# Up and gate of an FFN by Strassen's seven block products, with the second half's transformed rows kept in DRAM

## The chip, the cores and the metric

The kernel runs on all eight cores of one Trainium2 chip, one program per core. Each core takes 1024 tokens (every fourth token of one of the two sequences) through the whole layer; nothing passes between the cores. The time is device microseconds of the slowest core. TensorE (PE) multiplies into PSUM; VectorE (DVE), ScalarE (ACT) and GpSimd (POOL) work on the results; SyncE (SP) and POOL issue transfers.

## The reference

```python
def _L0_attn_ref(x, Wq, bq, Wk, bk, Wv, bv):        # x: (2, 4096, 2048), 16 heads of 128, 4 groups
    q = jnp.einsum('bse,hed->bhsd', x, Wq) + bq[None, :, None, :]
    ...
    scores = jnp.where(causal[None, None, :, :], -jnp.inf, scores)
    attn = jax.nn.softmax(scores, axis=-1)
    out = jnp.einsum('bhqk,bhkd->bhqd', attn, v)
    return out.transpose(0, 2, 1, 3).reshape(x.shape[0], s, h * d)

def _L0_ffn_ref(input, SU_ug, SU_dp, Wscale_ug, Wscale_dp, W_up, W_gate, W_down):   # INTER = 8192
    x = fwht(x * SU_ug) / SCALE
    x_up = x @ W_up.T * (Wscale_ug[:INTER] * SCALE)
    x_gate = x @ W_gate.T * (Wscale_ug[INTER:] * SCALE)
    x = jax.nn.silu(x_gate) * x_up
    x = fwht(x * SU_dp) / SCALE
    x = x @ W_down.T * (Wscale_dp * SCALE)
    return x.reshape(input.shape)

x = _layernorm(x + _L0_attn_ref(x, ...), axis=-1)
x = _layernorm(x + _L0_ffn_ref(x, ...), axis=-1)
```

`fwht` is the Walsh-Hadamard transform over the last axis. The part that the change touches is `x_up`, `x_gate`, their gated product and the first half of the second `fwht`.

## The kernel before, in words

The program is written out instruction by instruction: each engine's order is the order of the code, and `p.w` makes an engine wait for a count that another engine, or a transfer, has reached. It runs through keys and values of the whole sequence, then 32 attention steps with the query projections, the first normalization and the first `fwht` woven in, then up and gate, then the second `fwht`'s other half with the down projection, then the last normalization.

**Up and gate.** The 8192 features are 64 tiles of 128 (`IC`), the 2048 inputs 16 tiles of 128 (`KC`), the 1024 tokens two halves of 512 (`HT`). The transformed inputs of half `hf` lie in SBUF as `t2[hf]`. A unit is one feature tile and one half: 16 matmuls of 128x128 by 128x512 for up into bank `k`, one Hadamard matmul, 16 for gate into bank `2 + k`, with `k` alternating. ACT applies SiLU to the gate bank (L849), DVE multiplies it with the up bank into `av` (L853). One unit later the Hadamard matmul (`stage1`, `h128`) transforms that `av` across the 128 features of the tile, DVE copies the result to `b1` (L789), and SP stores its two groups of 64 rows (L794) as two partitions' rows of `bt[hf]`, an SBUF array of 64 KB per partition and half. The weight tiles of up and gate come by POOL's transfers (L678, L679), which turn f32 into bf16, into a ring of three places; a place is loaded again when both units of its tile are done.

**Around it.** The first units are (0,0), (1,0), (2,0), (0,1), (1,1), (2,1), as tile and half; into the first three, a table (`insert`) puts what is left of the attention, and the scaling of the second half's inputs (`st1_mm` on PE, `st1_evac` on DVE, L602, banks 6 and 7 in turn). In the last unit it puts the first three matmuls of the down stage (`early`).

**Down.** `second(hf, j)` multiplies column block `j` of `bt[hf]` by `st2` and writes it back, copied by DVE and ACT in turn (L907, L910). In its first pass (`c = 0`) a step `i` does `second(0, i)` and the four matmuls of 256 columns of the first half's tokens, with `LAG2` = 3 steps between; the second half starts `skew` = 24 steps later. The down weights come in 32 pieces by POOL into six places (`wd_load`).

## Time and profile before

| | us |
|---|---|
| median of 3 runs | 2042.03 (2041.94 to 2042.09) |
| profiled execution, span of the slowest core (core 5) | 2042.6 |
| spans of the eight cores in it | 2040.0 to 2042.6 |
| up and gate, first SiLU to last | 648.0 to 1560.6 |
| PE busy | 2003.4 |

The span is the time from the first to the last instruction of a core; the profiled execution has no other time than that. Matmuls overlap, so that the duration of one (0.38 us for 512 columns) says less than the distance of two starts. "Idle before" is the time that an engine stood still ahead of an instruction, with what ended it.

### The profile page before, as it was taken

The numbers are of one execution on the slowest core, as the hardware profiler recorded it, in microseconds if no ns is written. First come the engines' busy times: TensorE is split into PE (matmuls) and PEld (weight loads), VectorE is DVE, ScalarE is ACT, GpSimd is POOL, SyncE is SP. The second block draws the span as 40 slices with busy tenths as digits, with TensorE's granted clock in tenths as the row PEclk, the third lists the DMA queues.
The fourth block names the chain that finished last, engine by engine and source line by source line (L and its number), as shares of the span: only waits on it lengthen the run. The fifth ranks groups of instructions, "written<-read, shape, count | busy, mean of one in ns | idle before, by whom it ended". The sixth has DMA issues, their size and how long they took to land.

```text
span 2042.6 us, 30366 instructions; the slowest of 8 cores (2040.0 to 2042.6 us)
## 1 busy us (share of the span) xinstructions
PE 2003.4 (98%) x11760; PEld 1040.4 (51%) x11760; DVE 529.1 (26%) x1088; ACT 487.0 (24%) x637; POOL 247.6 (12%) x611
## 2 busy tenths in 40 slices
PE   6999999999999999999999999999999999999998
PEld 2444466666665444444444444444445754444457
DVE  0111134444456212112222112122114520303034
ACT  0010188888884000001000011000012400000002
POOL 2000033333332000000000000000000000000001
PEclk9999999999999999999999999999999999999999
DMA  9895133333314545555455554545554754747468
GB/s 144 135 157 90 31 70 76 87 80 81 76 48 84 100 84 98 90 93 95 86 101 87 95 94 89 100 84 98 91 93 83 127 114 78 153 78 162 73 143 262
DMA packets 90812, 204.90 MB, mean 100 GB/s; under 512 B 11568, under 2 KB 51504, under 8 KB 85680
## 3 DMA queue, kind: packets, MB, share of 16 engines
q0 software_dynamic: 33392, 140.69, 42.1%
q1 hardware_dynamic: 57280, 62.27, 11.1%
q8 instruction: 97, 1.59, 0.3%
q14 instruction: 43, 0.35, 0.1%
HBM read 293.26 MB, written 23.07 MB: 155 GB/s over the span
## 4 chain that ended last, share of the span: by engine, by line
PE 96%; DMA 2%; DVE 1%; ACT 0%; issue 0%; POOL 0%; DVEq 0%; ACTq 0%; POOLq 0%
PE PS L181 96%; DMA AR<-xkv 2%; ACT AR L450 0%; POOL AR L221 0%; DVE AR L497 0%; DVE AR L380 0%; DVE mv L556 0%; DVE stat L512 0%; DVE rcp L490 0%; ACT AR L1074 0%; POOL AR L464 0%; DVE AR L853 0%; DVE AR L285 0%; ACT AR L849 0%; DVE AR L602 0%
## 5 line engine op out<-in xcount | busy, mean ns | idle before, releaser
L181 PE MATMUL PS<-AR 128*128 128x512 bf16 (+3 forms) x11296 | 1968.9, 333 | 27.7 <-DMA AR<-WkT 17.7
L181 PEld LDWEIGHTS PS<-AR 128*128 128x128 bf16 x11296 | 1002.7, 98 | 966.4 <-issue 50.9
L450 ACT ACTIVATE AR<-PS,negc 128x1024 bf16<-128x1024 f32 (+7 forms) x384 | 322.8, 864 | 77.7 <-PE PS L181 65.0
L849 ACT ACTIVATE AR<-PS,sgate 128x512 bf16<-128x512 f32 x128 | 87.9, 687 | 825.4 <-PE PS L181 814.5
L853 DVE SCALAR_TENSOR_TENSOR AR<-PS,scombo,AR 128x512 bf16<-128x512 f32 x128 | 96.1, 751 | 441.4 <-ACT AR L849 441.4
L789 DVE CAST AR<-PS 128x512 bf16<-128x512 f32 x128 | 88.6, 692 | 270.0 <-PE PS L181 270.0
L464 POOL TENSOR_TENSOR AR<-AR,maskb 128x128 bf16<-128x128 bf16 x256 | 110.9, 434 | 188.0 <-ACT AR L450 115.3
L678 POOL DMA_DIRECT2D AR<-WupT x64 | 33.9, 530 | 819.7 <-PE PS L181 819.7
L1066 ACT ACT_TABLE_LOAD x1 | 1.3, 1283 | 345.6 <-DVE mv L1064 345.6
L953 DVE TENSOR_TENSOR a_b<-PS,AR 128x512 f32<-128x512 f32 (+1 forms) x16 | 9.5, 621 | 280.7 <-PE PS L181 268.9
L285 DVE TENSOR_TENSOR AR<-PS,AR 128x512 bf16<-128x512 f32 x32 | 21.5, 689 | 214.4 <-PE PS L181 142.3
L818 POOL DMA_DIRECT2D AR<-WdownP x32 | 16.9, 531 | 428.3 <-PE PS L181 404.6
L280 ACT ACTIVATE AR<-PS,bkc 128x512 bf16<-128x512 f32 x32 | 21.3, 687 | 175.8 <-PE PS L181 175.7
L181 PE MATMUL PS<-AR,st 128*128 128x512 bf16 x160 | 54.1, 379 | 0.5 <-DVE AR L602 0.4
L907 DVE CAST AR<-PS 128x512 bf16<-128x512 f32 x63 | 43.5, 690 | 32.7 <-PE PS L181 32.7
L181 PE MATMUL PS<-AR,h 128*128 128x512 bf16 x128 | 48.5, 379 | 0.0
L910 ACT CAST AR<-PS 128x512 bf16<-128x512 f32 x62 | 36.3, 585 | 46.5 <-PE PS L181 46.5
L497 DVE SCALAR_TENSOR_TENSOR AR<-PS,rcp,AR 128x128 f32<-128x128 f32 x128 | 39.0, 346 | 7.8 <-DVE rcp L490 2.8
L535 DVE CAST AR<-PS 128x512 bf16<-128x512 f32 x32 | 22.1, 692 | 53.6 <-PE PS L181 53.6
L679 POOL DMA_DIRECT2D AR<-WgateT x64 | 34.2, 535 | 3.1 <-issue 2.9
L545 DVE CAST AR<-PS 128x512 bf16<-128x512 f32 x32 | 22.1, 690 | 44.1 <-PE PS L181 44.1
L380 DVE TENSOR_SCALAR AR<-PS,bqc 128x512 bf16<-128x512 f32 x32 | 23.9, 746 | 32.7 <-PE PS L181 32.7
(70 smaller groups left out, 326.9 us busy)
## 6 DMA issues: line engine op xcount, KB each, us to landing
AR<-WupT POOLq DMA_DIRECT2D x64, 512.0 KB, 7.1
AR<-WgateT POOLq DMA_DIRECT2D x64, 512.0 KB, 10.9
AR<-WdownP POOLq DMA_DIRECT2D x32, 1024.0 KB, 11.2
AR<-AR SPq DMA_DIRECT2D x256, 64.0 KB, 4.9
AR<-xkv POOLq DMA_DIRECT2D x6, 2048.0 KB, 23.6
...
```

The lines of the kernel that those rows point to most:

```text
L181: return pe.matmul(o, lhsT, rhs, start=start, stop=stop, skip_group_check=True)
L380: free[bk] = q_tok[h][hf] = p.inc(dv.tensor_scalar(Qs[h % 3][:, hf * HT:(hf + 1) * HT], bank(bk), bqc[:, h:h + 1], None, ALU.add), "dv")
L450: et = p.inc(ac.activation(ebuf[:, :, cs:], sps[:, :, cs:], AF.Exp, bias=negc[:, 0:1], scale=INV_SQRT_D), "ac")
L464: e_tok[i][1] = p.inc(gp.tensor_tensor(ebuf[:, :, cs:cs + 64], ebuf[:, :, cs:cs + 64], mask2, ALU.mult), "pl")
L497: h1t = p.inc(dv.scalar_tensor_tensor(sl, ops[:, a, 0:D], rcp[:, 2 * ob + a: 2 * ob + a + 1], sl, ALU.mult, ALU.add), "dv")
L678: p.inc(gp.dma_start(wup[c % 3], WupT[c][:, :]), f"ug{c % 3}", 16)
L679: ug_tok[c] = p.inc(gp.dma_start(wgt[c % 3], WgateT[c][:, :]), f"ug{c % 3}", 16)
L789: free[bk] = t_ = p.inc(dv.tensor_copy(b1[s_], bank(bk)), "dv")
L849: at = p.inc(ac.activation(gsl[k], bank(2 + k), AF.Silu, bias=0.0, scale=sgate[:, c:c + 1]), "ac")
L853: t_ = p.inc(dv.scalar_tensor_tensor(av[k], bank(k), scombo[:, c:c + 1], gsl[k], ALU.mult, ALU.mult), "dv")
L907: acc_free[bk] = p.inc(dv.tensor_copy(bts(hf, j), bank(bk)), "dv")
L910: acc_free[bk] = p.inc(ac.copy(bts(hf, j), bank(bk)), "ac")
```

## The change

Three tiles at the start and the last tile are computed as before, in units. The other 60 go in 30 pairs. For a pair, gate and then up is a 2x2 product: two feature tiles, two halves of the inputs (eight tiles each, `HK`), two halves of the tokens. The blocks of the weights are `a11`, `a12` (first tile, first and second half of the inputs), `a21`, `a22`; those of the inputs `B11`, `B21` (first half of the tokens), `B12`, `B22`. The result block (r, c) is feature tile r and half c.

A phase (`phase`) is one of the two matrices of a pair: seven products of eight matmuls, into four banks, three of which take two products. DVE and ACT form the four result blocks from them, through f32 tiles in SBUF (`tmp`); `use` applies SiLU (gate) or the gated product (up) to each. The two blocks that are ready last are left to the start of the next phase (`tails`). The five sums of input blocks (`b_sum`) are made once, in the first units; the five sums of weight blocks (`a_sum`) are made by DVE in the phase ahead, two of them in place. All Hadamard results of the pairs are copied by ACT.

The input sums, the weight sums and `tmp` take the place of `bt[1]`. The second half's Hadamard results are therefore stored in a DRAM array, `scr_b`, and come back into `bt[1]` by 16 loads, issued by SP in the last unit (`bt1_load`). The down stage starts its second half 64 steps after the first instead of 24.

```diff
-O_WD = [O_XQ + 8 * K1, O_T2, O_T2 + 8 * K1, O_XQ, O_XQ + 16 * K1, O_T2 + 16 * K1]
+O_WD = [O_XQ + 16 * K1, O_T2, O_T2 + 8 * K1, O_XQ, O_XQ + 8 * K1, O_T2 + 16 * K1]
...
+O_BS = 64 * K1
+O_S = O_BS + 40 * K1
+O_TMP = O_S + 12 * K1
...
+NSTD = 3
+NPAIR = (IC - NSTD - 1) // 2
+HK = KC // 2
...
+    scr_b = nc.dram_tensor("scr_b", [128, IC * HT], BF16, kind="Internal")
...
+        raw = [vb(O_XQ + i * 8 * K1, 2 * KC * 128) for i in range(3)]
+        sums = [[vb(O_S + i * 6 * K1 + k * 2 * K1, HK * 128) for k in range(3)]
+                for i in range(2)]
+        bs = [vb(O_BS + i * 8 * K1, HK * HT) for i in range(5)]
+        tmp = [vf(O_TMP + i * 2 * K1, HT) for i in range(6)]
...
-        order = [(0, 0), (1, 0), (2, 0), (0, 1), (1, 1), (2, 1)]
-        for c in range(3, IC - 2):
-            order += [(c, 0), (c, 1)]
-        order += [(IC - 2, 0), (IC - 1, 0), (IC - 2, 1), (IC - 1, 1)]
+        order = [(c, hf) for hf in range(2) for c in range(NSTD)]
...
+            if eng is dv:
+                t_ = p.inc(dv.tensor_copy(b1[s_], bank(bk)), "dv")
+            else:
+                t_ = p.inc(ac.copy(b1[s_], bank(bk)), "ac")
+            free[bk] = t_
+            p.w(sy, t_, att_pe)
+            dst = bt[0] if hf == 0 else scr_b
+            if (c, hf) == (IC - 1, 1):
+                dst = bt[1]
+                p.w(sy, *bt1_ready)
...
+        phases = [(i, m) for i in range(NPAIR) for m in range(2)]
+        NP = len(phases)
...
+            i, m = phases[n]
+            c, r = NSTD + 2 * i, ring(n)
+            src = (WgateT, WupT)[m]
+            p.w(gp, *toks)
+            p.inc(gp.dma_start(raw[r][:, 0:KC * 128], src[c][:, :]), f"ug{r}", 16)
+            raw_tok[n] = p.inc(gp.dma_start(raw[r][:, KC * 128:], src[c + 1][:, :]),
+                               f"ug{r}", 16)
...
+        def b_sum(i, lo=0, hi=HK):
+            x_, y_, op = [(B21, B11, ALU.subtract), (B11, B12, ALU.add), (B11, B22, ALU.add),
+                          (B12, B22, ALU.subtract), (B21, B22, ALU.add)][i]
+            p.w(dv, att_pe, *t2_tok[0], *(t2_tok[1] if i else ()))
+            if i > 1:
+                p.w(dv, *xr_free[13], *xr_free[14], *xr_free[15])
+            sl = slice(lo * HT, hi * HT)
+            bs_tok[i] = p.inc(dv.tensor_tensor(bs[i][:, sl], x_[:, sl], y_[:, sl], op), "dv")
...
+        def a_sum(n, k):
+            a11, a12, a21, a22 = blocks(n)
+            s5, s1, s2 = sums[n % 2]
+            dst, x_, y_, op = [(s5, a11, a12, ALU.add), (s1, a11, a22, ALU.add),
+                               (s2, a21, a22, ALU.add), (a12, a12, a22, ALU.subtract),
+                               (a21, a21, a11, ALU.subtract)][k]
+            p.w(dv, raw_tok[n], sum_free[n % 2])
+            if k >= 3:
+                p.w(dv, s_tok[n][2])
+            s_tok[n][k] = p.inc(dv.tensor_tensor(dst, x_, y_, op), "dv")
...
+        def product(bk, a, b, first, *toks):
+            p.w(pe, *toks)
+            for kc in range(HK):
+                inst = mm(bank(bk), a[:, kc * 128:(kc + 1) * 128], b[:, kc * HT:(kc + 1) * HT],
+                          first and kc == 0, kc == HK - 1)
+            return p.inc(inst, "pe")
...
+        def use(n, blk, src, tok):
+            i, m = phases[n]
+            c, k = NSTD + 2 * i + blk[0], slot[blk]
+            if m == 0:
+                p.w(ac, tok, gsl_free[k])
+                t_ = p.inc(ac.activation(gsl[k], src, AF.Silu, bias=0.0,
+                                         scale=sgate[:, c:c + 1]), "ac")
+                gate_tok[blk] = t_
+                return t_
+            p.w(dv, tok, gate_tok[blk], av_free[k])
+            t_ = p.inc(dv.scalar_tensor_tensor(av[k], src, scombo[:, c:c + 1], gsl[k],
+                                               ALU.mult, ALU.mult), "dv")
+            gsl_free[k] = t_
+            pend.append((k, c, blk[1], t_))
+            return t_
...
+            m5 = product(bP, s5, B22, True, free[bP], s_tok[n][0])
+            while tails:
+                tails.popleft()()
+            some(2)
+            p.w(ac, m5, tmp_free[4])
+            m5c = p.inc(ac.copy(m5s, bank(bP)), "ac")
+            m4 = product(bQ, a22, b21_11, True, free[bQ], raw_tok[n], bs_tok[0])
+            p.w(dv, m4, m5c, tmp_free[2 * m])
+            dt = p.inc(dv.tensor_tensor(d, bank(bQ), m5s, ALU.subtract), "dv")
+            tmp_free[4] = dt
+            some(1)
+            m1 = product(bR, s1, b11_22, True, free[bR], s_tok[n][1], bs_tok[2])
+            p.w(dv, m1, dt, tmp_free[2 * m + 1])
+            et = p.inc(dv.tensor_tensor(e_, bank(bR), d, ALU.add), "dv")
+            some(2)
+            if m == 0 and pend:
+                stage1(*pend.popleft(), spare, eng=ac)
+            m3 = product(bP, a11, b12_22, False, m5c, bs_tok[3])
+            p.w(ac, m3, tmp_free[5])
+            ct = p.inc(ac.copy(c12s, bank(bP)), "ac")
+            free[bP] = [ct, use(n, (0, 1), bank(bP), ct)]
+            if m == 0 and pend:
+                stage1(*pend.popleft(), spare + 1, eng=ac)
+            m2 = product(bQ, s2, B11, False, dt, s_tok[n][2])
+            sum_free[n % 2] = m2
+            p.w(dv, m2, ct)
+            ft = p.inc(dv.tensor_tensor(c12s, c12s, bank(bQ), ALU.subtract), "dv")
+            p.w(dv, ft, et)
+            gt_ = p.inc(dv.tensor_tensor(e_, e_, c12s, ALU.add), "dv")
+            tmp_free[5] = gt_
+            free[bQ] = [ft, use(n, (1, 0), bank(bQ), ft)]
+            m7 = product(bR, a12, b21_22, False, et, s_tok[n][3], bs_tok[4])
+            p.w(dv, m7, dt)
+            t11 = free[bR] = p.inc(dv.tensor_tensor(d, bank(bR), d, ALU.add), "dv")
+            if m == 1:
+                stage1(*pend.popleft(), spare, eng=ac)
+            m6 = product(bZ, a21, b11_12, True, free[bZ], s_tok[n][4], bs_tok[1])
+            if m == 1:
+                stage1(*pend.popleft(), spare + 1, eng=ac)
+            def c11_out():
+                tmp_free[2 * m] = use(n, (0, 0), d, t11)
+            def c22_out():
+                p.w(dv, m6, gt_)
+                t22 = free[bZ] = p.inc(dv.tensor_tensor(e_, bank(bZ), e_, ALU.add), "dv")
+                tmp_free[2 * m + 1] = use(n, (1, 1), e_, t22)
+            tails.extend((c11_out, c22_out))
+            return m6
...
+        insert[(1, 7)].append(lambda: b_sum(0, 0, 4))
+        insert[(1, 11)].append(lambda: b_sum(0, 4, 8))
+        insert[(2 * NSTD - 1, 16 + 6)].append(lambda: [a_sum(0, k) for k in range(5)])
+        for u, (c, hf) in enumerate(order):
+            gt = unit(u, c, hf, c)
+            if hf == 1:
+                raw_load(c, gt)
+            if NSTD - 1 <= u <= NSTD + 1:
+                b_sum(u - 1)
+                if u == NSTD - 1:
+                    b_sum(4)
+        for n in range(NP):
+            if n == NP - 2:
+                for k in range(2):
+                    insert[(2 * NSTD, (8, 14)[k])].append(
+                        lambda k=k: stage1(*pend.popleft(), 4 + k, eng=ac))
+                while tails:
+                    tails.popleft()()
+                insert[(2 * NSTD, 16)].append(lambda: [a_sum(n, k) for k in range(5)])
+                unit(2 * NSTD, IC - 1, 0, (NP - 2) % 3)
+            done = phase(n, n not in (NP - 3, NP - 1))
+            if n + 3 < NP - 2:
+                raw_load(n + 3, done)
+            elif n + 3 == NP - 2:
+                last_load(done)
+            elif n + 3 < NP + 1:
+                raw_load(n + 2, done)
+            if n == NP - 2:
+                wd_load(0, done)
+        while tails:
+            tails.popleft()()
+        bt1_ready = [("dv", p.n["dv"]), ("ac", p.n["ac"]), done]
+        for k in range(1, 4):
+            wd_load(k, done)
+        bl_tok = [None] * 8
+        def bt1_load():
+            p.w(sy, *bt1_ready, b1_tok[2], b1_tok[3])
+            for q in range(8):
+                for g in range(2):
+                    rows = slice(g * 64, g * 64 + IC - 1)
+                    lo, hi = q * 8 * HT, (q + 1) * 8 * HT
+                    bl_tok[q] = p.inc(sy.dma_start(bt[1][rows, lo:hi], scr_b[rows, lo:hi]),
+                                      f"bl{q}", 16)
+        insert[(2 * NSTD + 1, 4)].append(lambda: stage1(*pend.popleft(), 4, eng=ac))
+        insert[(2 * NSTD + 1, 12)].append(lambda: (
+            stage1(*pend.popleft(), 5, eng=ac), bt1_load()))
+        for j in range(LAG2):
+            insert[(2 * NSTD + 1, 16 + 11 + 2 * j)].append(lambda j=j: early(j))
+        ffn_pe = unit(2 * NSTD + 1, IC - 1, 1, (NP - 2) % 3)
...
-            p.w(pe, b1_tok[2 * hf], b1_tok[2 * hf + 1], acc_free[bk])
+            p.w(pe, b1_tok[2 * hf], b1_tok[2 * hf + 1], bl_tok[j // 8] if hf else None,
+                acc_free[bk])
...
-            lag, skew = (LAG2, SKEW + 8) if c == 0 else (0, SKEW)
+            lag, skew = (LAG2, IC) if c == 0 else (0, SKEW)
```

PE in the stage's middle, before: two units; `AR,h` is the Hadamard matmul, every other row a weight tile by `t2`; `waits` names the engine or transfer waited for.

```order
L181 MATMUL PS<-AR 128x512 [waits ug1]
L181 MATMUL PS<-AR 128x512 x15
L181 MATMUL PS<-AR,h 128x512 [waits dv]
L181 MATMUL PS<-AR 128x512 [waits ac]
L181 MATMUL PS<-AR 128x512 x31
L181 MATMUL PS<-AR,h 128x512 [waits dv]
L181 MATMUL PS<-AR 128x512 [waits ac]
```

PE in an up phase, now, from its second product (m4) to its end; m1 follows m4 without a wait, then m3, m2, m7, a Hadamard matmul, m6, and another.

```order
L193 MATMUL PS<-AR 128x512 [waits ac,ug1]
L193 MATMUL PS<-AR 128x512 x15
L193 MATMUL PS<-AR 128x512 [waits ac]
L193 MATMUL PS<-AR 128x512 x7
L193 MATMUL PS<-AR 128x512 [waits dv]
L193 MATMUL PS<-AR 128x512 x7
L193 MATMUL PS<-AR 128x512 [waits dv]
L193 MATMUL PS<-AR 128x512 x7
L193 MATMUL PS<-AR,h 128x512 [waits dv]
L193 MATMUL PS<-AR 128x512 x8
L193 MATMUL PS<-AR,h 128x512 [waits dv]
```

Where 16 or 32 matmuls stood between two waits, eight or sixteen do, and five of the waits are for DVE.

DVE in the stage's middle, before: gated product and copy of the Hadamard result in turn.

```order
L853 SCALAR_TENSOR_TENSOR AR<-PS,scombo,AR 128x512 [waits ac]
L789 CAST AR<-PS 128x512 [waits pe,b13]
L853 SCALAR_TENSOR_TENSOR AR<-PS,scombo,AR 128x512 [waits ac]
L789 CAST AR<-PS 128x512 [waits pe,b10]
L853 SCALAR_TENSOR_TENSOR AR<-PS,scombo,AR 128x512 [waits ac]
```

DVE in an up phase, now, from the addition with m1 to the last gated product; L895 are weight sums, L974 and L976 the additions of m2, L982 that of m7, L995 that of the gate's or up's m6.

```order
L959 TENSOR_TENSOR AR<-PS,AR 128x512 [waits pe,dv]
L895 TENSOR_TENSOR AR<-AR 128x1024 [waits dv]
L895 TENSOR_TENSOR AR<-AR 128x1024
L919 SCALAR_TENSOR_TENSOR AR<-PS,scombo,AR 128x512 [waits ac]
L974 TENSOR_TENSOR AR<-AR,PS 128x512 [waits pe]
L976 TENSOR_TENSOR AR<-AR 128x512 [waits dv]
L919 SCALAR_TENSOR_TENSOR AR<-PS,scombo,AR 128x512
L982 TENSOR_TENSOR AR<-PS,AR 128x512 [waits pe]
L919 SCALAR_TENSOR_TENSOR wmt<-AR,scombo,wmt 128x512 [waits dv]
L995 TENSOR_TENSOR AR<-PS,AR 128x512 [waits pe]
L919 SCALAR_TENSOR_TENSOR wmt<-AR,scombo,wmt 128x512 [waits dv]
```

The copy has gone to ACT; ten instructions stand where two stood, most of them waiting for PE or for the one before.

PE at the end of the stage, before, from inside the last unit; `AR,st` are the first matmuls of the down stage, `b10` and `b11` the stores of the first half.

```order
L181 MATMUL PS<-AR 128x512 [waits ac]
L181 MATMUL PS<-AR 128x512 x3
L181 MATMUL PS<-AR,st 128x512 [waits b10,b11]
L181 MATMUL PS<-AR 128x512 x4
L181 MATMUL PS<-AR,st 128x512
L181 MATMUL PS<-AR 128x512 x4
L181 MATMUL PS<-AR,st 128x512 [waits dv]
L181 MATMUL PS<-AR 128x512 x4
L181 MATMUL PS<-AR,st 128x512
L181 MATMUL PS<-AR 128x256 [waits wd0]
L181 MATMUL PS<-AR 128x256
L181 MATMUL PS<-AR 128x256 [waits dv]
```

PE there now, from the first Hadamard matmul (tile 61, first half) in the last unit.

```order
L193 MATMUL PS<-wmt,h 128x512 [waits dv]
L193 MATMUL PS<-AR 128x512 x8
L193 MATMUL PS<-wmt,h 128x512 [waits dv]
L193 MATMUL PS<-AR 128x512 x15
L193 MATMUL PS<-AR,st 128x512 [waits b10,b11]
L193 MATMUL PS<-AR 128x512 x2
L193 MATMUL PS<-AR,st 128x512
L193 MATMUL PS<-AR 128x512 x2
L193 MATMUL PS<-AR,st 128x512 [waits dv]
L193 MATMUL PS<-AR 128x512
L193 MATMUL PS<-AR,st 128x512 [waits ac]
L193 MATMUL PS<-AR 128x256 [waits wd0]
```

The last Hadamard matmul of the first half has moved into the last unit, 23 matmuls and another Hadamard matmul ahead of the reader of its stores.

## Rows read from the trace of the kernel before

**Rows 1.** The page: busy time and share by engine; the chain that ended last

```profile
PE 2003.4 (98%) x11760; PEld 1040.4 (51%) x11760; DVE 529.1 (26%) x1088; ACT 487.0 (24%) x637; POOL 247.6 (12%) x611
PE 96%; DMA 2%; DVE 1%; ACT 0%; issue 0%; POOL 0%; DVEq 0%; ACTq 0%; POOLq 0%
```

**Rows 2.** Windows, core 5: length, busy time of each engine, clock, DMA share, GB/s

```profile
core 5: us, PE busy (x) PEld busy (x) DVE busy (x) ACT busy (x) POOL busy (x), PEclk, DMA share, GB/s
700.00:1500.00 800.00, 800.00 (x3708) 362.73 (x3707) 162.04 (x225) 76.95 (x112) 59.13 (x112) 1.00 0.53 93
```

**Rows 3.** Timeline of PE: start and length in us; two units of the stage

```profile
673.01 7.07 PE L181 MATMUL PS<-AR 128*128 128x512 bf16 x32
...
701.50 7.07 PE L181 MATMUL PS<-AR 128*128 128x512 bf16 x32
```

**Rows 4.** Groups by line and shape, whole span: busy us, mean ns; idle before

```profile
L853 DVE SCALAR_TENSOR_TENSOR AR<-PS,scombo,AR 128x512 bf16<-128x512 f32 x128 | 96.1, 751 | 441.4 <-ACT AR L849 441.4
...
L849 ACT ACTIVATE AR<-PS,sgate 128x512 bf16<-128x512 f32 x128 | 87.9, 687 | 825.4 <-PE PS L181 814.5 <-DVE AR L602 10.8
...
L910 ACT CAST AR<-PS 128x512 bf16<-128x512 f32 x62 | 36.3, 585 | 46.5 <-PE PS L181 46.5
...
L953 DVE TENSOR_TENSOR a_b<-PS,AR 128x512 f32<-128x512 f32 x12 | 7.9, 688 | 276.0 <-PE PS L181 267.4 <-DMA scr_h<-a_b 8.5
...
L1083 DVE TENSOR_SCALAR AR<-AR,r,nmr 128x1024 f32<-128x1024 f32 x4 | 3.3, 814 | 5.9 <-DMA AR<-scr_h 5.4 <-DVE nmr L1071 0.5
...
L953 DVE TENSOR_TENSOR a_b<-PS,AR 128x256 f32<-128x256 f32 x4 | 1.6, 420 | 4.8 <-DMA scr_h<-a_b 3.3 <-PE PS L181 1.5
```

**Rows 5.** Timeline of all engines: a Hadamard matmul and the copy of it

```profile
1000.43 0.38 PE L181 MATMUL PS<-AR,h 128*128 128x512 bf16 x1
...
1000.64 7.07 PE L181 MATMUL PS<-AR 128*128 128x512 bf16 x32
1000.98 0.69 DVE L789 CAST AR<-PS 128x512 bf16<-128x512 f32 x1 [2.15 <-PE PS L181]
```

**Rows 6.** Timeline of DVE, then of PE: scaling of the second half's inputs begins

```profile
650.07 0.68 DVE L590 COPY a_b<-PS 128x512 f32<-128x512 f32 x1
652.13 0.69 DVE L789 CAST AR<-PS 128x512 bf16<-128x512 f32 x1 [1.38 <-PE PS L181]
652.73 0.68 DVE L602 TENSOR_TENSOR AR<-PS,a_b 128x512 bf16<-128x512 f32 x1
...
654.02 0.38 PE L181 MATMUL PS<-AR,st 128*128 128x512 bf16 x1
```

**Rows 7.** Timeline of all engines: the end of the stage

```profile
1560.62 0.69 ACT L849 ACTIVATE AR<-PS,sgate 128x512 bf16<-128x512 f32 x1 [7.08 <-PE PS L181]
1561.40 0.75 DVE L853 SCALAR_TENSOR_TENSOR AR<-PS,scombo,AR 128x512 bf16<-128x512 f32 x1 [1.01 <-ACT AR L849]
...
1562.30 0.38 PE L181 MATMUL PS<-AR 128*128 128x256 bf16 x2 [1.41 <-DVE AR L853]
```

**Rows 8.** One line's instructions: ns min/median/max; the second weight tile's loads

```profile
L679 POOL DMA_DIRECT2D AR<-WgateT x64: 528/536/538, 619.9 to 1518.1; - x64
...
DMA to landing us min/median/max: 8.7/10.9/19.0
```

**Rows 9.** The same for the stores of Hadamard results, issued by SP

```profile
L794 SPq DMA_DIRECT2D AR<-AR x256: 463/492/1482, 653.1 to 1567.0; - x128
...
DMA to landing us min/median/max: 4.4/4.9/10.0
```

**Rows 10.** Timeline of PE in the down stage: a step and the next but one

```profile
1567.30 0.38 PE L181 MATMUL PS<-AR,st 128*128 128x512 bf16 x1
...
1568.61 0.38 PE L181 MATMUL PS<-AR,st 128*128 128x512 bf16 x1
```

**Rows 11.** The page, DMA queues: packets, MB, share of 16 engines' span

```profile
q0 software_dynamic: 33392, 140.69, 42.1%
q1 hardware_dynamic: 57280, 62.27, 11.1%
```

87 lines of the change are left out of this document (53 added, 34 removed).

## The prediction

> **What bounds the kernel now.** I read the page first, then the windows, then single rows. The engine totals and the chain of waits [rows 1] name one engine: TensorE (PE) is busy 2003.4 of 2042.6 us and carries 96% of the chain that ended last. The windows [rows 2] say the same of the stage that the change touches: between 700 and 1500 us PE is busy 800.00 of 800.00 us, VectorE (DVE) 162.04, ScalarE (ACT) 76.95, and the DMA engines are busy 53%. So a matmul that goes away here shortens the span by its full start-to-start time, as long as nothing else becomes the last to arrive. What a matmul costs is read from starts, not from durations, which overlap: in the timeline of PE [rows 3] the 32 matmuls of one unit start at 673.01 and those of the unit four later at 701.50. A unit is 32 matmuls and one Hadamard matmul: 28.49 / (4 x 33) = 0.2158 us each, 7.12 us a unit.
>
> The profiled execution spans 2042.6 us, the median of the runs is 2042.03; I work differences from the trace and set them against 2042.0.
>
> **What is removed.** Sixty of the 64 feature tiles go in 30 pairs. A pair has two phases, gate and up, of seven products of eight matmuls: 56 where four times 16 = 64 stood. 60 phases x 8 = 480 matmuls fewer; the order shows the same, 11,756 to 11,276. 480 x 0.2158 = **103.6 us**. A phase with its two Hadamard matmuls lasts 58 x 0.2158 = 12.52 us on PE; two units took 14.24.
>
> **What is added inside a phase, and why I cost it at nothing.** DVE gets, per phase, five sums of weight blocks (128x1024 bf16) for the next phase, six additions of 512 columns, and in the up phase four gated products. The 512-column additions are priced by the row of TENSOR_TENSOR from PSUM, 0.69 us, the gated product at 0.75 [rows 4]. No row shows a sum of two bf16 tiles in SBUF, so I bound it: the two TENSOR_TENSOR rows of 512 and 256 columns, 688 and 420 ns [rows 4], give 1.05 ns a column and 0.15 fixed; at that rate 1024 columns take 1.22 us, at twice the rate 0.69. The scaling of 1024 f32 columns from SBUF takes 0.81 [rows 4], nearer to the lower end, so I take 0.69 and keep 1.22 for the range. The Trainium skill, VectorE: DVE Perf Modes, section on the perf-mode tier table, gives 1224 ns for 2048 such columns, which would be an estimate of about 0.69 here; no run here shows it.
> A pair then costs DVE 10 x 0.69 + 12 x 0.69 + 4 x 0.75 = 18.2 us, at the upper bound 23.5, against 25.04 on PE. ACT gets, per pair, four copies of products, four SiLUs and four copies of Hadamard results at 0.58 to 0.69 [rows 4]: 7.4 us.
>
> Busy shares are not enough, since DVE works in order. A result is read 0.34 us after PE goes on: a matmul issued at 1000.43 is followed 0.22 later, and the copy of it starts at 1000.98 [rows 5]. DVE to ACT and to PE cost 0.10 and 0.15 [rows 7]. I walk DVE through an up phase with the dear sums, counting from the phase's first matmul: addition for the gate's last block 0.34 to 1.03; two sums to 3.47; difference m4-m5 (m4 read from 3.79) to 4.48; a sum to 5.70; addition with m1 to 6.39; two sums to 8.83; gated product (0,1) to 9.58; two additions to 10.96; gated product (1,0) to 11.71; addition with m7 to 12.40; then the next phase's first gated product, addition and product, to 2.07 in it. PE asks for these: the m4 bank at 6.90, the m1 bank at 8.63, the product (1,0) for its Hadamard matmul at 12.30. The last is the tightest, 11.71 + 0.15 = 11.86: 0.44 us early; with sums of 0.69 over a microsecond. In the gate phase, which starts 2.07 late on DVE, the same banks are free at 5.2 and 7.1, wanted at 7.34 and 9.06. So a phase hides all of this, and with sums of up to 1.37 us.
>
> Weights: a phase needs two tiles, issued when phase n ends for phase n+3, summed in n+2. If a landing L is too long, DVE stands at the sums, then come two sums and the difference (2.2 with the wait), then m2, m7, the Hadamard matmuls and m6 (5.4): two phases take L + 7.6. Two phases are 25.04, so L may be 17.4. The second tile of a pair lands after 10.9 us (8.7 to 19.0) [rows 8]. Costed at nothing; the DMA share rises from 53% to 53 x 14.24 / 12.52 = 60%.
>
> **What is added at the edges.** Five terms, each on the path:
> - The first block sum of the inputs is put on DVE just ahead of the scaling of the second half's inputs. DVE was idle there for 1.38 us before 652.13 [rows 6], from 650.75. Two pieces of 2048 columns, 1.22 each (0.15 + 2048 x 0.52), end at 653.3; the Hadamard copy and the first scaling follow by 654.6, and PE wants that bank at 654.02 [rows 6]: **0.7 us**; with pieces of 2.29, 2.8.
> - The other four input sums (4096 columns, 2.29 or 4.43 each) and the first five weight sums stand on DVE before the last gated product of unit six, which frees the bank of m4. Cheap: the weight sums begin 2.2 before the unit's end and end 1.25 after it, the product at 2.0, PE there at 1.73: **0.4**. Dear: from 19.5 before that end DVE has 4 x 4.43 + 3 x (0.69 + 0.75) + 5 x 1.22 + 0.75 = 28.9 us, until 9.4: 7.8.
> - Tile 63's first unit stands ahead of the last pair and ends in bank 0, which the pair's first product needs. The end of the stage before shows this chain [rows 7]: SiLU, gated product, then PE. 0.34 + 0.69 + 0.10 + 0.75 + 0.15 = **2.0**.
> - Its second unit starts in the bank of a Hadamard result that ACT has still to copy: 0.34 + 0.58 + 0.15 = **1.1**.
> - In that unit the Hadamard matmul of tile 61 stands 24 matmuls (5.2 us) ahead of the first one that reads the stored rows. Copy, two stores on SP (0.5 apart, 4.9 to land [rows 9]) and the wait are 0.34 + 0.58 + 0.07 + 0.49 + 4.9 + 0.15 = 6.5: **1.3**; a landing of 10.0, the longest, makes it 6.5. Ahead of it before, a whole half unit more lay between.
> Sum 5.5, bounds 4 to 20. The wait of 1.41 us of PE at the end of the stage [rows 7] stays: the bank and its reader are the same.
>
> **Reload of the second half.** 126 stores go to DRAM and sixteen loads (8.3 MB) come back, asked for in the last unit. The first is wanted when 64 steps of the down stage have run, and a step takes 0.655 [rows 10]: 42 us, the last eighth at 42 + 7 x 5.2 = 78. The hardware queue moved 62.27 MB in 11.1% of 16 engines' time, 275 GB/s when at work [rows 11]: 30 us; five pieces of the down weights at the software queue's 164 GB/s are 32. Together 62, under 78: costed at nothing. Behind the loads on SP stand the last store and the residual loads, wanted after 42 us. The later start of the second half moves PE work and adds none.
>
> **The forecast:** 2042.0 - 103.6 + 5.5 = 1943.9, say **1944 us**, with the bounds 1942 to 1959.
>
> **Rivals.**
> 1. DVE decides in the phases. For it: 73 to 94% of the pair is taken, in order, with waits on its own results. Against: it needs sums over 1.37 us, beyond the dear end. At 1.5 us DVE's pair is 11.3 + 15 = 26.3: 30 x 1.26 = 38 us, so 1982.
> 2. The reload is late. Each of its loads has 63 rows where every load before has 64 or 128. If such a load is spread over 9 of the 16 engines, it takes 30 x 16/9 = 53 us, with 32 of down weights 85 against 78: about 8 us, so 1952. The Trainium skill, DMA: Bandwidth & Descriptors, section on why a DMA increments its semaphore by 16, states that rule: the engines used are the largest number up to 16 that divides the row count. No row of before has such a count.
> 3. The weights are late, slower than before. The place is the wait of DVE for the tiles of phase n+3. At L = 19.0, the longest seen [rows 8], a phase takes 13.3: 47 us, 1991. A phase is longer than two units (14.24) from L = 20.9; at 22 it is 14.8, and the time 2081. For it: GpSimd issues these loads, beside a DVE that is four times as busy. Against: its issue takes 528 to 538 ns in all 64 [rows 8] and the median L would have to double. The Trainium skill, SBUF — State Buffer, on the trap that DVE blocks DMA, says that GpSimd cannot write descriptors while a DVE instruction holds the port they share. By that rule two issues would each wait for one instruction, up to 2.4 us, and 13.3 is still below 17.4; the trace shows no issue held up.
>
> **How the numbers follow.** Forecast 0.69; rival 1 0.10; rival 2 0.13; rival 3 0.08, half of it slower. Two runs of this kernel are told apart from about 0.2%, 4 us. Faster 0.95, same 0.01, slower 0.04. The range has to hold the forecast's bounds, rival 2 and the near part of rival 1: 1940 to 1970.
>
> **What would show it.** In the changed profile PE should stay fully busy in the phases, a phase start every 12.5 us, weight sums of 0.69 and DVE at about 73%; waits of PE for DVE of 0.4 to 2 at the edges alone. PE waits for DVE in every pair would show rival 1, DVE waits for the weights rival 3, PE waits for scr_b rival 2. The forecast is wrong if a sum takes over 1.37 us or the sum of the edges is over 20.

## The result, and the profile after

The changed kernel takes **1983.7 us** (median; 1983.4 to 1983.9), the one before 2042.1: a ratio of **0.9714, 95% interval 0.9702 to 0.9726**. It is faster by 58 us where 98 were forecast, and lies 14 us above the predicted range. The profiled executions say the same: their spans went from 2042.6 to 1982.4 us. In some executions the cores of one die or of both run at a lower clock, whatever the kernel; all times and ratios here are of the other executions.

The page of the changed kernel: busy time of the engines, the granted clock of PE by fortieths of the span, the DMA queues, and the chain that ended last (of before: [rows 1] and [rows 11]).

```profile
PE 1893.8 (96%) x11071; PEld 994.6 (50%) x11280; DVE 878.8 (44%) x1632; ACT 627.3 (32%) x879; POOL 248.0 (13%) x611
...
PEclk9999999999999999999999999999987999999999
...
q0 software_dynamic: 33392, 140.69, 41.6%
q1 hardware_dynamic: 58432, 70.53, 16.6%
...
PE 89%; DMA 4%; SPq 2%; DVE 1%; issue 1%; ACT 1%; POOL 0%; DVEq 0%; ACTq 0%; POOLq 0%
```

The same clock row of the kernel before:

```profile
PEclk9999999999999999999999999999999999999999
```

Two things to see. PE's share of the chain fell from 96 to 89%; DMA has 4% where it had 2, and SP's queue stands there with 2%. And the clock, flat in the kernel before, dips at one place, the slices from 1437 to 1536 us: the end of the stage and what follows.

Windows of the changed kernel, columns as in [rows 2]: the steady part of the stage, then its end with the first part of the down stage.

```profile
core 4: us, PE busy (x) PEld busy (x) DVE busy (x) ACT busy (x) POOL busy (x), PEclk, DMA share, GB/s
...
700.00:1450.00 750.00, 743.58 (x3394) 338.37 (x3461) 504.93 (x766) 218.97 (x356) 62.97 (x120) 1.00 0.69 104
1450.00:1560.00 110.00, 68.42 (x461) 47.19 (x469) 37.89 (x61) 26.44 (x46) 1.97 (x4) 0.83 0.65 152
```

For 750 us PE is as good as never idle, with DVE busy 67% of the time (73% were worked out) and the DMA engines 69% (60%). In the 110 us behind, PE is busy 68. The group of the weight sums, then the same DVE addition of two pairs that follow each other:

```profile
L895 DVE TENSOR_TENSOR AR<-AR 128x1024 bf16<-128x1024 bf16 x300 | 194.7, 682 | 4.4 <-DMA AR<-WupT 3.5
```

```profile
1199.80 0.69 DVE L982 TENSOR_TENSOR AR<-PS,AR 128x512 f32<-128x512 f32 x1 [0.17 <-PE PS L193]
...
1224.84 0.69 DVE L982 TENSOR_TENSOR AR<-PS,AR 128x512 f32<-128x512 f32 x1 [0.17 <-PE PS L193]
```

A pair lasts 25.04 us, twice the 12.52 of the forecast, and a sum 682 ns where 0.69 was taken. So the difference lies in the window 1450:1560. PE's timeline there, the rows that begin after a wait:

```profile
1449.33 1.02 PE L193 MATMUL PS<-AR 128*128 128x512 bf16 x4 [0.88 <-ACT AR L806]
...
1468.35 0.59 PE L193 MATMUL PS<-AR,st 128*128 128x512 bf16 x1 [12.60 <-DMA AR<-AR]
...
1473.36 1.03 PE L193 MATMUL PS<-AR 128*128 128x256 bf16 x6 [1.40 <-DVE AR L1027]
...
1536.02 1.06 PE L193 MATMUL PS<-AR 128*128 128x256 bf16 x4 [22.91 <-DMA AR<-AR]
1546.58 1.01 PE L193 MATMUL PS<-AR 128*128 128x256 bf16 x4 [4.24 <-DVE AR L1128]
```

Three long waits, 12.60, 22.91 and 4.24 us. The row at 1473.36 is the one at 1562.30 of [rows 7], PE going on after the last gated product, with the same wait of 1.4. Up to it the kernel gained 88.9 us (98.1 were forecast), of which 3.2 lie ahead of the stage: the first SiLU starts at 644.80 where it started at 648.01. From there to the end it takes 509.0 us where it took 480.3: 28.7 given back, of which 27.1 are the last two waits.

What was asked for in that window, first by GpSimd (POOL), then by SP:

```profile
1448.78 1.59 POOL L836 DMA_DIRECT2D AR<-WdownP  x3 [11.77 <-PE PS L193]
1472.07 1.07 POOL L836 DMA_DIRECT2D AR<-WdownP  x2 [21.70 <-PE PS L193]
```

```profile
1449.26 3.22 SPq L814 DMA_DIRECT2D AR<-AR  x4
...
1469.94 26.24 SPq L1075 DMA_DIRECT2D AR<-scr_b  x16
1496.59 6.34 SPq L814 DMA_DIRECT2D AR<-AR  x2
1535.62 1.78 SPq L1101 DMA_DIRECT2D AR<-scr_h  x4
1537.44 0.43 SPq L1116 DMA_DIRECT2D AR<-ws_dp  x1
```

The stores of tiles 62 and 61 (1449.26, tile 61's two last) go out beside three down-weight pieces of 1 MB. The reload (1469.94) holds SP for 26.24 us in the issue of sixteen loads, and not evenly, as the issue times (ns, min, median and max) of its first eleven and its last five show:

```profile
L1075 SPq DMA_DIRECT2D AR<-scr_b x11: 305/337/647, 1469.9 to 1474.0; - x11
```

```profile
L1075 SPq DMA_DIRECT2D AR<-scr_b x5: 2132/3187/7398, 1474.4 to 1493.8; - x5
```

The last store (1496.59, tile 63's second half) comes behind them. The residual loads and the scales ws_dp (a row for each partition, 1 MB in all) wait for that store to land (1535.62, 1537.44), and DVE for ws_dp, which PE then feels as the 4.24:

```profile
1545.09 0.76 DVE L1174 TENSOR_TENSOR a_b<-PS,AR 128x256 f32<-128x256 f32 x2 [5.50 <-DMA AR<-ws_dp]
```

The landing times of line 814's stores between 1440 and 1560 us, min, median and max, where [rows 9] had 4.4/4.9/10.0 for the same stores before, and where those of 700 to 1400 us here have 1.9/5.6/12.1:

```profile
DMA to landing us min/median/max: 1.9/14.8/36.3
```

### The profile page after: what moved, and what is told of

The parts are those of the page before. It is cut to its first block, busy times and chain, and to the rows that moved or that the text cites. A ratio compares the mean times of both kernels' runs of the same rounds, so it can differ in the third digit from the quotient of the medians.

```text
span 1982.4 us, 30895 instructions; the slowest of 8 cores (1974.9 to 1982.4 us)
## 1 busy us (share of the span) xinstructions
PE 1893.8 (96%) x11071; PEld 994.6 (50%) x11280; DVE 878.8 (44%) x1632; ACT 627.3 (32%) x879; POOL 248.0 (13%) x611
## 4 chain that ended last, share of the span: by engine, by line
PE 89%; DMA 4%; SPq 2%; DVE 1%; issue 1%; ACT 1%; POOL 0%; DVEq 0%; ACTq 0%; POOLq 0%
PE PS L193 89%; DMA AR<-AR 2%; DMA AR<-xkv 1%; SPq L1075 1%; ACT AR L469 1%; DMA scr_b<-AR 1%; DMA AR<-ws_dp 0%; POOL AR L240 0%; DVE AR L516 0%; SPq L814 0%; DVE stat L531 0%; DVE AR L526 0%; DVE AR L959 0%; DVE AR L953 0%; DVE AR L399 0%
## 5 line engine op out<-in xcount | busy, mean ns | idle before, releaser
L193 PE MATMUL PS<-AR 128*128 128x512 bf16 (+2 forms) x10624 | 1863.5, 330 | 65.6 <-DMA AR<-AR 22.9
L193 PEld LDWEIGHTS PS<-AR 128*128 128x128 bf16 x10816 | 956.7, 98 | 916.9 <-issue 60.1
L895 DVE TENSOR_TENSOR AR<-AR 128x1024 bf16<-128x1024 bf16 x300 | 194.7, 682 | 4.4 <-DMA AR<-WupT 3.5
L806 ACT CAST AR<-PS 128x512 bf16<-128x512 f32 x122 | 71.2, 583 | 233.4 <-PE PS L193 233.4
L304 DVE TENSOR_TENSOR AR<-PS,AR 128x512 bf16<-128x512 f32 x32 | 21.5, 688 | 211.2 <-PE PS L193 139.4
L966 ACT COPY AR<-PS 128x512 f32<-128x512 f32 x60 | 35.1, 585 | 171.2 <-PE PS L193 138.4
L953 DVE TENSOR_TENSOR AR<-PS,AR 128x512 f32<-128x512 f32 x60 | 41.5, 691 | 74.5 <-PE PS L193 74.5
L974 DVE TENSOR_TENSOR AR<-AR,PS 128x512 f32<-128x512 f32 x60 | 41.2, 687 | 68.5 <-ACT AR L806 55.8
L193 PE MATMUL PS<-AR,st 128*128 128x512 bf16 x146 | 56.9, 390 | 13.3 <-DMA AR<-AR 12.6
L1128 DVE CAST AR<-PS 128x512 bf16<-128x512 f32 x63 | 43.4, 689 | 57.4 <-PE PS L193 33.9
L914 ACT ACTIVATE wmt<-AR,sgate 128x512 bf16<-128x512 f32 x60 | 43.3, 722 | 62.4 <-DVE AR L995 33.2
L853 POOL DMA_DIRECT2D AR<-WgateT x30 | 15.9, 530 | 360.3 <-PE PS L193 360.3
L1131 ACT CAST AR<-PS 128x512 bf16<-128x512 f32 x62 | 36.3, 585 | 76.7 <-PE PS L193 75.1
L853 POOL DMA_DIRECT2D AR<-WupT x30 | 15.8, 528 | 344.3 <-PE PS L193 344.3
L995 DVE TENSOR_TENSOR AR<-PS,AR 128x512 f32<-128x512 f32 x60 | 41.5, 691 | 36.3 <-PE PS L193 34.3
L959 DVE TENSOR_TENSOR AR<-PS,AR 128x512 f32<-128x512 f32 x60 | 41.5, 692 | 27.4 <-PE PS L193 27.4
```

Source lines behind the costliest of these rows:

```text
L193: return pe.matmul(o, lhsT, rhs, start=start, stop=stop, skip_group_check=True)
L806: t_ = p.inc(ac.copy(b1[s_], bank(bk)), "ac")
L895: s_tok[n][k] = p.inc(dv.tensor_tensor(dst, x_, y_, op), "dv")
L914: t_ = p.inc(ac.activation(gsl[k], src, AF.Silu, bias=0.0, scale=sgate[:, c:c + 1]), "ac")
L953: dt = p.inc(dv.tensor_tensor(d, bank(bQ), m5s, ALU.subtract), "dv")
L959: et = p.inc(dv.tensor_tensor(e_, bank(bR), d, ALU.add), "dv")
```

## The experiments

Two theories for the 40 us. **A**, for the first wait: the weight pieces issued just ahead fill the DMA engines, so that a 64 KB store lands late. **B**, for the others: the reload of 8.3 MB stands on SP ahead of smaller transfers that are wanted sooner. Against B stands the prediction's rival 2: the reload's 63 rows go over 9 of 16 engines, and that slowness is the cause. Against A and B together stands a **limit by bytes**: what is in flight in this window is too much for the measured rate, and whatever is put first makes something else late. In the expectations theory C is B told more exactly and rival D the limit by bytes; that of the second experiment calls rival 2 theory B. A kernel without the reload, meant to show what it costs as a whole, gave no result; the orders below have to show it. Times are medians; each kernel's ratio is to the kernel before, run on the same chip.

### The down-weight pieces later

Theory A alone: the three pieces are asked for at the end of the last unit.

```diff
-        for k in range(1, 4):
-            wd_load(k, done)
 ...
         ffn_pe = unit(2 * NSTD + 1, IC - 1, 1, (NP - 2) % 3)
 ...
+        for k in range(1, 4):
+            wd_load(k, ffn_pe)
```

> Pieces 1 to 3 of the down weights are asked for at the end of the last unit instead of ahead of it; all else as in the changed kernel (1983.7 us, where PE waits 12.6 us in the last unit for the store of tile 61, then 22.9 us for the store of tile 63 at the step where the second half starts, then 4.2 for DVE). Theory A, the three pieces hold up the store of tile 61: its wait falls to under 3 us; but the pieces now run beside the reload, whose end moves by up to 19 us (three pieces at the software queue's 164 GB/s), so that the second wait grows by 8 to 16 us and the time stays at 1978 to 1990. Rival, the store is slow by itself or stands too close to its reader: the first wait stays at 10 to 13 us.

Measured: 1988.6 us (two executions), 0.9732 [0.9690, 0.9774]. PE's waits in its timeline:

```profile
1459.72 0.38 PE L193 MATMUL PS<-AR,st 128*128 128x512 bf16 x1 [2.18 <-DMA AR<-AR]
...
1476.92 1.01 PE L193 MATMUL PS<-AR 128*128 128x256 bf16 x4 [2.85 <-DMA AR<-WdownP]
1538.43 0.59 PE L193 MATMUL PS<-AR,st 128*128 128x512 bf16 x1 [30.87 <-DMA AR<-AR]
1549.31 1.01 PE L193 MATMUL PS<-AR 128*128 128x256 bf16 x4 [4.63 <-DVE AR L1128]
```

The first wait fell from 12.60 to 2.18, so A names its cause. The whole gained nothing: the weights now run beside the reload, and the wait for the last store grew from 22.91 to 30.87.

### The reload on all sixteen engines

Rival 2: each load is cut into one of 48 and one of 15 rows.

```diff
-                for g in range(2):
-                    rows = slice(g * 64, g * 64 + IC - 1)
+                for g, a, b in [(g, a, b) for g in range(2) for a, b in ((0, 48), (48, IC - 1))]:
+                    rows = slice(g * 64 + a, g * 64 + b)
```

> Each load of the reload is cut into one of 48 rows and one of 15 rows, in place of 63; the same bytes in the same order on the same queue. Theory B, the 63 rows go over 9 of the 16 DMA engines (the DMA share between 1500 and 1530 us of the changed kernel's trace is 0.57, and 9/16 is 0.56) and all that stands behind them on SP waits for that: the share goes to about 0.9 or more while the reload runs, its end comes some 25 us earlier, the wait of 22.9 us falls to under 4 and that of DVE for ws_dp with it; time 1955 to 1962. Rival, only the order on SP counts, or DRAM sets the speed of the reload: share unchanged, 1980 to 1988.

Measured: 1984.0 us, 0.9717 [0.9675, 0.9759]. A window within the reload, of the changed kernel first, then of this one:

```profile
1500.00:1515.00 15.00, 13.00 (x99) 9.58 (x98) 6.91 (x10) 6.15 (x11) 0.00 (x0) 1.00 0.56 154
```

```profile
1500.00:1515.00 15.00, 14.90 (x115) 11.25 (x116) 8.19 (x12) 6.43 (x11) 0.00 (x0) 1.00 1.05 207
```

Rival 2's fact is right: the DMA share was 0.56, nine sixteenths, and became 1.05. The Trainium skill, DMA: Bandwidth & Descriptors, section on why a DMA increments its semaphore by 16, gives that rule, and the trace agrees for these loads on SP. But the rate rose only from 154 to 207 GB/s, by a third where the engines rose by 16/9, and the time stayed, outside the 1955 to 1962 expected of rival 2: the second wait fell to 15.07 us, the others were 15.21 and 4.43. The nine engines alone do not explain the loss with the queue in this order.

### The last store from another queue

Theory B: ScalarE issues the last store, so that it does not stand behind the reload on SP.

```diff
-            p.w(sy, t_, att_pe)
+            q_ = ac if (c, hf) == (IC - 1, 1) else sy
+            p.w(q_, t_, att_pe)
 ...
-                b1_free[s_] = b1_tok[s_] = p.inc(sy.dma_start(
+                b1_free[s_] = b1_tok[s_] = p.inc(q_.dma_start(
```

> The last store (tile 63, second half) is issued by ACT instead of SP, so that it no longer stands behind the sixteen loads; the reload is as in the changed kernel. Theory B (the reload is slow and everything behind it on SP is late): PE no longer waits for the store, but the scale row ws_dp and the residual loads stay behind the reload on SP, DVE waits for them about 15 to 20 us some three steps later and PE for DVE; time 1974 to 1984. Rival, the store's place alone costs the 22.9 us: the time falls by 22 to 30 us, to 1954 to 1962.

Measured: 1982.9 us, 0.9703 [0.9680, 0.9727]. DVE's timeline at the step that needs ws_dp:

```profile
1540.66 0.76 DVE L1175 TENSOR_TENSOR a_b<-PS,AR 128x256 f32<-128x256 f32 x2 [17.27 <-DMA AR<-ws_dp]
```

The wait for the store is gone, and PE waits 16.3 us for DVE instead, which waits for ws_dp, still behind the reload on SP. That is B's point: the place on the queue counts, and more than one transfer stands there.

### The reload behind them all

Theory B fully: the reload is issued on SP after the last store, the residual loads and ws_dp.

```diff
-        insert[(2 * NSTD + 1, 12)].append(lambda: (
-            stage1(*pend.popleft(), 5, eng=ac), bt1_load()))
+        insert[(2 * NSTD + 1, 12)].append(lambda: stage1(*pend.popleft(), 5, eng=ac))
 ...
             wrow_tok = p.inc(sy.dma_start(wrow, ws_dp[:, :]), "wrow", 16)
+            bt1_load()
```

> The sixteen loads of the reload are issued by SP behind the last store, the residual loads and ws_dp instead of ahead of them; all else as in the changed kernel (1983.7 us). Theory C, what costs 22.9 + 4.2 us is that the store of tile 63 is wanted at step 64 (42 us) but stands behind all 8.3 MB, which are not wanted as a whole before 78 us: both waits fall to under 2 us together, the first wait of 12 to 15 us in the last unit stays, time 1952 to 1958. Rival D, the DMA engines cannot bring the rows in time in any order (the three runs that timed it show the reload and what runs beside it taking 58 to 66 us): PE then waits for the eighths of scr_b instead, 10 to 20 us in sum, time 1964 to 1976.

Measured: 1970.2 us, 0.9644 [0.9625, 0.9663], 13 us less than the changed kernel by one reordering. PE's waits by releaser (us in all, times, longest):

```profile
PE PS L193 <- DMA AR<-AR: 15.8, 1, 15.8
...
PE PS L193 <- DMA AR<-scr_b: 6.9, 2, 4.1
```

It lies in the range of rival D, not in B's 1952 to 1958. The store of tile 61 still waits (A), ws_dp no longer, and now the reload itself is late twice, 6.9 us. That is the sign that the prediction named for rival 2; but the reload also starts 28 us later here, at 1498.23 where it was 1469.94, and this run does not tell nine engines from a late start.

### Both edits

The later weight pieces and the reload behind them all.

> The late reload of e6_reload_last together with the late down weights of e1_wd_late. Theories A and C add: first wait about 2 us, a wait for the second weight piece of about 3, second wait and that of DVE under 2: 1942 to 1950. Rival D: weights and reload now share the same 60 us, and the sum of the waits for scr_b and the down weights is 10 to 20 us: 1955 to 1966.

Measured: 1972.0 us, 0.9647 [0.9624, 0.9671]: the two gains do not add, and it is later than either expectation. The same view, then a window within the reload:

```profile
PE PS L193 <- DMA AR<-scr_b: 21.5, 6, 6.0
...
PE PS L193 <- DMA AR<-AR: 2.2, 1, 2.2
```

```profile
1500.00:1530.00 30.00, 22.22 (x154) 15.50 (x151) 14.67 (x28) 9.11 (x16) 0.53 (x1) 0.89 0.62 175
```

13.6 us gained at the first wait came back as 14.6 at the reload, which now runs beside the weights at first. It looks like a limit by bytes, but the DMA share is 0.62 while PE waits: not all engines are taken, so the nine engines of rival 2 can be the cause as well.

### The reload from GpSimd

The later weight pieces, and the reload issued by GpSimd at the end of the last unit, right behind them.

```diff
-            p.w(sy, *bt1_ready, b1_tok[2], b1_tok[3])
+            p.w(gp, *bt1_ready, b1_tok[2], b1_tok[3])
 ...
-                    bl_tok[q] = p.inc(sy.dma_start(bt[1][rows, lo:hi], scr_b[rows, lo:hi]),
+                    bl_tok[q] = p.inc(gp.dma_start(bt[1][rows, lo:hi], scr_b[rows, lo:hi]),
 ...
+        for k in range(1, 4):
+            wd_load(k, ffn_pe)
+        bt1_load()
```

> Late down weights as in e1_wd_late, and the reload issued by GpSimd behind the first three of these pieces, so that SP carries none of it. Theories A and C: first wait about 2 us, no wait for the store or for ws_dp, no wait for scr_b as the rows come in the order in which they are wanted (three pieces 19 us, then 8.3 MB at about 205 GB/s, 40 us, against 78): 1941 to 1948. Rival D: PE waits 5 to 15 us for scr_b or for the fifth piece: 1950 to 1962.

Measured: 1956.5 us, 0.9576 [0.9558, 0.9595], some 8 us over what was expected of A and B, and in the range of rival D, though by another wait than it names. PE's timeline, DVE's, and a window within the reload:

```profile
1459.68 0.38 PE L193 MATMUL PS<-AR,st 128*128 128x512 bf16 x1 [2.39 <-DMA AR<-AR]
...
1517.53 1.01 PE L193 MATMUL PS<-AR 128*128 128x256 bf16 x4 [7.22 <-DVE AR L1128]
```

```profile
1516.03 0.76 DVE L1174 TENSOR_TENSOR a_b<-PS,AR 128x256 f32<-128x256 f32 x2 [8.19 <-DMA AR<-ws_dp]
```

```profile
1500.00:1515.00 15.00, 10.25 (x78) 7.45 (x77) 4.16 (x7) 5.22 (x9) 0.00 (x0) 1.00 1.03 255
```

No wait for scr_b is left. From GpSimd the same loads of 63 rows fill all the engines, so the rule that the prediction cites for the row count holds here for SP's loads alone; the rate is 196 to 255 GB/s between 1470 and 1530. What is late is ws_dp again: it is no longer behind the reload on a queue, yet its 1 MB took 31.1 us to land beside it.

### ws_dp first, and then the early matmuls later

Both start from the kernel with the reload from GpSimd. First ws_dp is asked for at the end of the last unit, ahead of the residual loads; then, on top, the first matmuls of the down stage stand later in that unit, behind the Hadamard matmul that waits for a store.

```diff
+        p.w(sy, ffn_pe)
 ...
+        wrow_tok = p.inc(sy.dma_start(wrow, ws_dp[:, :]), "wrow", 16)
 ...
-            wrow_tok = p.inc(sy.dma_start(wrow, ws_dp[:, :]), "wrow", 16)
```

> e7_reload_pool (1956.6 us) with the scale row ws_dp asked for on SP at the end of the last unit, ahead of the last store and the residual loads. Theory C, what is left in e7 is DVE's wait for ws_dp that lands 31 us after its issue beside the reload (PE waits 7.2 us for DVE, and runs at half clock behind it): both go, 1944 to 1950, which is the forecast of the steady part with the edges (1944). Rival D: the wait moves to the residual loads or to scr_b, 1952 to 1957.

```diff
-            insert[(2 * NSTD + 1, 16 + 11 + 2 * j)].append(lambda j=j: early(j))
+            insert[(2 * NSTD + 1, 31)].append(lambda j=j: early(j))
```

> e10_wrow_first with the first three matmuls of the down stage moved from matmuls 27, 29 and 31 of the last unit to its end, so that the store of tile 61 has 0.9 us more. The wait of 2.4 us in the last unit falls to about 1.5; the three copies then stand closer to their readers, 0 to 1 us: 1943 to 1950, no difference from e10 that can be measured, or 1 us.

Measured: 1956.2 us, 0.9571 [0.9555, 0.9588], and 1954.2 us, 0.9564 [0.9547, 0.9581], the fastest kernel of this study; the step between the two is within their intervals. Both lie above 1950, where the theory's range ends, since the wait moved once more, and not to the residual loads or scr_b, which rival D named. DVE's timeline in the first of them, then PE's in the second:

```profile
1562.65 0.42 DVE L1175 TENSOR_TENSOR wmt<-PS,AR 128x256 f32<-128x256 f32 x1 [11.93 <-DMA scr_h<-wmt]
```

```profile
1569.62 30.66 PE L193 MATMUL PS<-AR 128*128 128x512 bf16 x130 [5.52 <-DVE wmt L1175]
```

Now DVE waits for the buffers of the first results, which are free when their stores have landed. Those 128 KB stores share the engines with the reload and four more weight pieces, and the slowest DMA of their line in the second kernel took 50.7 us:

```profile
DMA to landing us min/median/max: 3.1/10.1/50.7
```

From 1470 to 1560 us the DMA engines are busy all the time (a share of 1.02, 200 GB/s), which fits a limit by bytes and does not prove one. Most of what is left of the loss can be placed: PE's row after the last gated product starts at 1464.12 in the second kernel, 98.2 us earlier than before, near the forecast's 98.1 for the stage, though 1.4 of it lie ahead of the first SiLU; from there to the end it takes 489.0 us, 8.7 more than before, of which 5.5 are this wait.

### The weight pieces early again

The kernel with ws_dp first, with the weight pieces where the changed kernel has them.

> e10_wrow_first with the down weights 1 to 3 asked for ahead of the last unit again, as in the changed kernel. Theory A: the wait for the store of tile 61 comes back, 12 to 15 us instead of 2.4, and the half clock behind it, 1.5 to 3: 10 to 15 us over e10, 1955 to 1963. Rival, the wait was an effect of the SP order: no difference from e10.

Measured: 1960.7 us, 0.9594 [0.9577, 0.9610]: 4.5 over the kernel with the late pieces, less than expected. PE's first wait is the 15.25 us of theory A,

```profile
1473.26 0.58 PE L193 MATMUL PS<-AR,st 128*128 128x512 bf16 x1 [15.25 <-DMA AR<-AR]
...
1478.67 0.58 PE L193 MATMUL PS<-AR 128*128 128x256 bf16 x2 [0.99 <-DVE AR L1027]
```

but the waits of 2.4, 1.6 and 6.6 us of the other kernel are gone: 15.3 against 10.6. Behind the row at 1478.67, where PE goes on after the last gated product, no wait for a transfer is left, and from there to the end it takes 481.0 us, 0.7 more than in the kernel before. So the reload and all that runs beside it do fit into the down stage when the three pieces have gone ahead; what remains there is theory A's wait. An order in which these pieces stand between the store of tile 61 and the reload was not run, so it is open whether both waits can be had away together, and the limit by bytes stays unproven.

### Weight sums doubled and tripled

The prediction's rival 1: would a dearer sum make DVE the bound? Behind each of the 290 sums that stand in the phases one more addition of the same size is put, then two, with all else as in the changed kernel (the edit shows one; for two it has `range(2)`).

```diff
-                    a_sum(*todo.popleft())
+                    n_, k_ = todo.popleft()
+                    p.w(dv, s_tok[n_][1] if k_ == 1 else None)
+                    a_sum(n_, k_)
+                    for _ in range(1):
+                        p.w(dv, s_tok[n_][1])
+                        a_sum(n_, 1)
```

> Each sum of weight blocks is made with one more addition of the same size behind it, 1.3 to 1.45 us instead of 0.64 to 0.69; results unchanged. The walk through DVE's queue (PE is first held where a sum takes more than 1.37 us): PE waits at most 0.3 us a pair, time 1982 to 1995. Rival, DVE has no such slack and each addition costs its time: five times 0.7 us in 58 phases, 203 us, time about 2180; half of that if only one phase of two is held.

> Each sum of weight blocks with two more additions of the same size behind it, about 2.0 us a sum instead of 0.64 to 0.69; results unchanged; the end of the stage as in the changed kernel. The walk through DVE's queue puts the first hold of PE at 1.37 us a sum; at 2.0 DVE's own work is 11.3 + 20 = 31.3 us a pair against 25.04 on PE, so PE waits for DVE in every pair, 29 x 6 = about 175 us: 2140 to 2190. If DVE does the queue faster than its rows (additions behind one another start 0.60 to 0.64 apart), 1.85 a sum: 2100. Rival, the sums are not on the path even so: under 2000.

Measured: 1987.7 us, 0.9729 [0.9713, 0.9746], and 2174.0 us, 1.0637 [1.0616, 1.0658]. The steady window of the two:

```profile
700.00:1450.00 750.00, 744.66 (x3445) 336.25 (x3445) 666.65 (x1050) 218.09 (x354) 61.80 (x117) 1.00 0.68 104
```

```profile
700.00:1450.00 750.00, 632.96 (x2743) 266.81 (x2744) 701.13 (x1094) 168.46 (x283) 49.65 (x94) 0.96 0.54 83
```

With DVE busy 89% of the time PE loses next to nothing in the phases, 4.1 us of waits for DVE in all of them; at three sums DVE is the bound and the kernel is slower than the one before. An addition takes 687 ns in both runs. The forecast's formula for a DVE-bound pair, 11.3 + 10 sums, gives 31.9 us at 3 x 0.687; the measured one is 25.04 + (2174.0 - 1983.7) / 30 = 31.4. Two additions are 1.37 us, the threshold itself, and there PE only begins to wait.

## Why the prediction was right or wrong

**Right: the gain in the phases.** 480 matmuls less at 0.2158 us are there in full: a pair takes 25.04 us. The step from PE as the bound [rows 2] to each matmul counted by its start-to-start time held because the walk through DVE's order held, and the doubled and tripled sums bound it from both sides.

**Right: the price of a sum.** No row of before had it; the value nearest to the cheap end, 0.69, was taken, and 682 ns were measured. The Trainium skill, VectorE: DVE Perf Modes, section on the perf-mode tier table, had 1224 ns for 2048 columns; the estimate of 0.69 us made from it agrees with the trace's 682 ns.

**Right: four of the five edges.** 0.7, 0.4, 2.0 and 1.1 were forecast; PE waited 0.2, 0.2, 1.9 and 0.9 there, as its waits between 640 and 1475 us list them (us in all, times, longest; line 1027 holds the second edge, the third, and the wait of 1.4 at the end of the stage):

```profile
PE PS L193 <- DMA AR<-AR: 12.6, 1, 12.6
PE PS L193 <- DVE AR L1027: 3.5, 3, 1.9
PE PS L193 <- ACT AR L806: 0.9, 1, 0.9
PE PS L193 <- DVE AR L621: 0.2, 1, 0.2
```

The wait of 1.4 stayed, as forecast. Rival 3, late weights, did not come: no wait for them stands in the list, and the sums' row above has DVE waiting 3.5 us for `WupT` in all.

**Wrong: the fifth edge**, the store of tile 61, "1.3; a landing of 10.0, the longest, makes it 6.5". It cost 12.6. The landing time was taken from stores beside less traffic; here three 1 MB pieces were asked for just ahead, which this prediction counted nowhere at that place. By an estimate they take 3 x 1.05 MB / 209 GB/s (the rate between 1452 and 1460 us) = 15 us, and the store landed 16 us after its issue. With the pieces later the wait was 2.18, with them early again 15.25.

**Wrong, and the larger part: the reload "costed at nothing".** Two things failed in that step.
- *The consumer.* The 62 us of transfers were held against 78, when the last eighth of the reload is wanted. But the step itself says that "behind the loads on SP stand the last store and the residual loads, wanted after 42 us". That sentence has no number behind it. With its own numbers it had one: 62 against 42 is 20 us late, and the wait was 22.9. That the two are so near is luck: of the five pieces in the 62 three had landed before the reload began, and the reload was slower than assumed. ws_dp, behind that store, was not named at all: 4.2 more. With the reload on GpSimd, ws_dp ahead of the last store and the weight pieces early, both waits were gone: 481.0 us from the last gated product to the end, against 480.3 before.
- *The rate.* 275 GB/s was the queue's mean when at work, over the whole kernel; in the windows within the reload the core moved 154 GB/s with nine engines and 207 with sixteen.

**Rival 2 was right in its fact and wrong in its place.** It looked for PE waiting for scr_b. In the changed kernel nothing waits for it, since what stands behind it is later still; with the reload put last on SP PE waits 6.9 to 21.5 us for it, of which a late start has a part that no run separates. Its own sum, 85 against 78, is 7 us and not 8.

**The sum.** Up to the end of the stage: -103.6 of matmuls; waits on the edges 0.2 + 0.2 + 1.9 + 0.9 + 12.6 = 15.8; gives -87.8 where -85.7 was measured from the first SiLU to the last (912.6 and 826.9 us). The clock was low after the long wait, which explains 1.2 of the difference (the six matmuls from 1468.35 on take 2.51 us; at 0.2158 each they take 1.29); 0.9 stay open. Ahead of the stage 3.2 more were gained, where the wait for the first weights was 14.3 us and had been 17.7. No part of the change is there, and the first SiLU of the other kernels of this study starts between 646.3 and 648.5. The down stage: 22.9 + 4.2 = 27.1 of 28.7. Together -60.2, the difference of the two spans.

**The chances.** Neither of the two signs named for a wrong forecast came: a sum took 0.682 us, not over 1.37, and the five edges sum to 15.8, not over 20. Both look at the stage, and the larger loss lay behind it. The range left out the one case that decided, because no rival had its place: a smaller transfer behind a large one.
